# A graph layer on one core: 48 matmuls and 22 splits and comparisons behind the last block, 66 operations more in each of two stretches

## The chip, the core and the metric

The kernel runs on one core of a Trainium2 chip. The metric is the device time of one execution in microseconds: 2484.85 us before the change, the median of two runs (2480.95 and 2488.75).

## What is computed

There are 6250 nodes with 256 features and 206250 edges, sorted by their destination. Each edge has a source, a relation (one of 16) and a weight. Each node is multiplied by the matrix of each relation, each edge takes the row of its source and relation times its weight, the edges of a destination are summed, and the node's own row is added and normalised:

```
transformed = jnp.einsum('ni,rio->rno', h, weight)
msg = transformed[rel_type, src] * norm
out = jax.ops.segment_sum(msg, dst, num_segments=h.shape[0])
x = _layernorm(x + out, axis=-1)
```

## The kernel before

The nodes are cut into 49 blocks of 128 (`NB`), a block into four parts of 32 nodes (`GROUPS`, `GN`). The kernel turns the sum around: it first sums, for each node and relation, the weighted rows of the sources, and multiplies with the matrices after that. A part's edges lie in up to 10 tiles of 128 edges; with the four tiles that two parts share a block has 44 steps (`plan`, `length`), 35 in block 0 and 43 in block 1.

One step, on all engines:

- GpSimd (POOL) gathers the 128 source rows of a tile from HBM into `rows` with one indirect DMA (`gather`, L557), 32 to 35 a block, one block ahead of its use. Before it reuses a row buffer it waits for the step that read it (`buffer_left`).
- VectorE (DVE) makes the tile's selection matrix `spread`: a comparison of `iota`, which lies in PSUM, with each edge's key, times the edge's weight (L786). It goes into one of 11 to 17 buffers (`spread`, or the free room of `below` and `w_raw`), so DVE may be up to 17 steps ahead.
- TensorE (PE) multiplies `rows` with `spread` in fp32, in two halves of 128 features, and sums in `ps_a` (L983). In the trace a fp32 matmul is two records.
- When a part is complete, ScalarE (ACT) copies its sums out of `ps_a` into `a_hi`, rounded to fp32r, four steps later in its own row (L857), and DVE takes the rest, `a_lo`, nine steps later (`lower_part`, L752). PE may open the part after next only when that is done.
- From step 8 on PE also multiplies the block before with the relation matrices, spread over the block's steps: `a_hi` with both parts of `w_parts` at once (512 columns, L942) and `a_lo` with the upper part (256 columns, L944), both in fp32r, into `ps_z`.
- At step 10 DVE and ACT normalise the block before that (`normalise`, L730 to L742, and L881), and SyncE (SP) stores its rows and loads the next own rows (L522, L523).

Once a block the edges of a later block are brought in, turned on PE (L926), copied by ACT (L835) and made into keys on DVE (`keys`, L702 to L720). In block 0 the 16 relation matrices are also split into an upper and a lower part (ACT L868, DVE L775). Each engine's order is the order of its own loop (`blocks` calls `tile_block` for k = 0 to 50); semaphores tie the engines together. `col_iota` is read once, at the start, to fill `iota`.

Behind the last block DVE normalises block 48, SP stores it with two DMAs (L527, L528) and every engine reads a flag and leaves (`uncounted`, L1004); the loops behind that flag are not run with these inputs.

Of the kernel before, what the change touches and what calls it, by code (L numbers as in the profile page):

```python
# [46 lines left out]
P = 128  # L47
# [40 lines left out]
def build(nc, x, src, dst, rel, norm, weight, out):  # L88
# [111 lines left out]
    with ExitStack() as ctx:  # L200
# [8 lines left out]
        def sem(name):  # L209
            return ctx.enter_context(nc.semaphore(name))  # L210
# [121 lines left out]


        general_weights_in = sem("general_weights_in")
        constants_made = sem("constants_made")
        acc_filled = sem("acc_filled")
        general_started = sem("general_started")
# [130 lines left out]
            return rows_in[pair(row)], upto[b, row]  # L468

        def fast_sync(sp):
            def load_edges(b):
# [138 lines left out]
        def fast_vector(dve):  # L612
# [83 lines left out]
            def keys(b):  # L696

                k = b % SLOTS

                dve.wait_ge(edges_copied, b + 1)  # L700
                m = meta[:, k, :, :]
                dve.tensor_copy(idx[:, k, :], m[:, 0, :]).then_inc(keys_made, 1)  # L702
                dve.wait_ge(blocks_counted, b)
                key_done(dve.scalar_tensor_tensor(out=key_a[:, :], in0=m[:, 1, :], scalar=float(R), in1=m[:, 2, :],
                                                  op0=ALU.mult, op1=ALU.add))
                base = block_base[:, b:b + 1]
                key_done(dve.scalar_tensor_tensor(out=key_all[:, :], in0=key_a[:, :], scalar=base,
                                                  in1=win_base[:, 0:BT], op0=ALU.subtract, op1=ALU.subtract))

                key_done(dve.scalar_tensor_tensor(out=key[:, k, BT:BT + GROUPS],  # L710
                                                  in0=key_a.rearrange("p (s j) -> p s j", j=PT)[:, :, 0], scalar=base,
                                                  in1=win_base[:, BT:BT + GROUPS], op0=ALU.subtract, op1=ALU.subtract))
                if b == 1:

                    dve.wait_ge(tile_counts_copied, 1)
                    key_done(dve.memset(key[:, k, BT:BT + 1], 0.0))
                for s in range(GROUPS):

                    n = GROUPS * (b - 1) + s
                    key_done(dve.scalar_tensor_tensor(out=key[:, k, PT * s:PT * s + PT], in0=tile_no[:, :],  # L720
                                                      scalar=tiles_of[:, n:n + 1], in1=key_all[:, PT * s:PT * s + PT],
                                                      op0=ALU.is_lt, op1=ALU.mult))
                count_keys(BT + GROUPS, win_width, k)
# [33 lines left out]
            def tile_block(b, sums, products, rows_):  # L757
                for t in range(length[b]):
                    n = start_of[b] + t
                    if b == NB - 2 and t == ENDED_AT:  # L760

                        dve.wait_ge(blocks_counted, NB)
                        dve.sem_inc(count_ended, 1)
                    if b == NB - 2 and t == FLAG_AT:
                        dve.wait_ge(flag_steps, 1)
                        dve.tensor_scalar(flag_f[:, :], ps_f[0:1, TOTAL_AT:TOTAL_AT + 1], float(E), None,
                                          ALU.not_equal).then_inc(flag_steps, 1)
                        dve.wait_ge(flag_steps, 2)
                        dve.tensor_copy(flag_i[:, :], flag_f[:, :]).then_inc(flag_steps, 1)
                    if sums:  # L770
                        if b == 0 and t in WEIGHTS_AT:
                            w = WEIGHTS_AT[t]

                            dve.wait_ge(w_upper_made, w + 1)
                            dve.tensor_tensor(w_parts[:, w, :, 1, :], w_raw[:, w % 2, :, :],  # L775
                                              w_parts[:, w, :, 0, :].bitcast(F32), ALU.subtract).then_inc(w_lower_made, 1)
                        for ahead in prepared(b, t, KEYS):
                            keys(ahead)
                        if b == 0 and t in seek:
                            seek[t]()  # L780
                        step = plan[b][t]
                        width = (step.end - step.first) * R

                        if last_user[n] >= 0:
                            dve.wait_ge(tiles_summed, signals(last_user[n]))
                        dve.tensor_scalar(spread_at(n)[:, 0:width], iota[:, 0:width],  # L786
                                          key[:, b % SLOTS, step.column:step.column + 1],
                                          meta[:, b % SLOTS, 3, step.row:step.row + 1],
                                          ALU.is_equal, ALU.mult).then_inc(spreads_made, 1)
                    for part in evacuated_at.get(n - LOWER_LAG, ()):  # L790
                        lower_part(part)
                    if rows_ and t == NORM_AT:
                        normalise(b)
# [15 lines left out]
            seek_samples()  # L809
            seek = {SEEK_ROW: seek_row, SEEK_EDGE: seek_edge, SEEK_TABLE: seek_table, SEEK_COPY: seek_copy}  # L810
            blocks(dve, tile_block)


        def runs(values):
# [4 lines left out]
        def fast_scalar(act):  # L819
# [41 lines left out]
            def tile_block(b, sums, products, rows_):  # L861
                for t in range(length[b]):
                    if sums:
                        if b == 0 and t in WEIGHTS_AT:
                            n = WEIGHTS_AT[t]

                            act.wait_ge(weights_in[n % 2], 16 * (n // 2 + 1))
                            act.activation(w_parts[:, n, :, 0, :], w_raw[:, n % 2, :, :], ACT.Copy).then_inc(  # L868
                                w_upper_made, 1)
                        for ahead in prepared(b, t, CONVERT):  # L870
                            convert_edges(ahead)
                        for ahead in prepared(b, t, COPY):
                            copy_edges(ahead)
                    for part in evacuated_at.get(start_of[b] + t - EVAC_LAG, ()):
                        evacuate(part)
                    if rows_ and t == NORM_AT:
                        if b == 2:

                            act.wait_ge(columns_made, 2)
                        wait(act, variance_steps, b, 2, -2)  # L880
                        act.activation(z_std[:, :], z_mv[:, 1:2], ACT.Sqrt, bias=eps_col[:, :]).then_inc(  # L881
                            deviation_made, 1)
# [2 lines left out]
            copy_edges(0)  # L885
            pack_edges()
            blocks(act, tile_block)

        def fast_tensor(pe):
            def seek_count():  # L890
# [106 lines left out]
            turn_edges(0)  # L997
            seek_count()
            blocks(pe, tile_block)

        def uncounted(eng):

# [210 lines left out]
```

## Time and profile before

| | |
|---|---|
| median of the runs | 2484.85 us (2480.95 to 2488.75) |
| span of the profiled execution | 2053.3 us; the page gives no other time of it |
| median less span | 431.6 us, outside the trace |
| busy, share of the span | PE 95%, PE weight loads 88%, DVE 62%, ACT 13%, POOL 75% |
| mean granted TensorE clock | 0.993 |

The span runs from the first instruction of the core to its last. Times in the rows are counted from its start. "Busy" leaves out semaphores, branches and the issuing of DMAs by a queue; an indirect DMA on POOL counts as busy while POOL works on it. PE's matmuls are pipelined, so the length of one is longer than the distance between two.

### The profile page before, as it was taken

What the parts mean: (1) busy time and instruction counts of PE and PEld (TensorE: products, weight loads), DVE (VectorE), ACT (ScalarE), POOL (GpSimd) and SP (SyncE); (2) the same over time, 40 slices, a digit from 0 to 9 for tenths busy, and PEclk for the clock granted to TensorE, in tenths of its full rate; (3) what the DMA queues carried; (4) which work ended last, traced back from release to release, by engine and by line L of the source; (5) the groups of instructions that cost most, each with busy time, mean ns of one, the idle gap of its engine ahead of it and who ended that gap; (6) DMA issues with size and microseconds to landing.
All of it is one profiled execution on the core that took longest, in us unless ns stands there. A gap on an engine that the chain in (4) does not pass through costs nothing. (4 is left out here: it accounts for less than half of the span.)

```text
span 2053.3 us, 33711 instructions
## 1 busy us (share of the span) xinstructions
PE 1949.3 (95%) x11962; PEld 1813.6 (88%) x11962; DVE 1264.7 (62%) x3579; ACT 272.9 (13%) x557; POOL 1536.3 (75%) x1649
## 2 busy tenths in 40 slices
PE   5899999999999999999999999999999999999998
PEld 4799999998889888998898898888898889988887
DVE  5666666666666666666566656666665656566554
ACT  1211111111111111111111111111111111111110
POOL 7777777777777777777777777777777777777774
PEclk8999999999999999999999999999999999999999
DMA  6544334344444444434344434344433434444332
GB/s 205 150 113 118 114 113 118 114 113 113 118 114 113 113 118 113 114 113 118 113 114 113 117 113 114 112 115 116 114 113 113 119 113 113 113 117 114 112 111 76
DMA packets 107715, 239.00 MB, mean 116 GB/s; under 512 B 31226, under 2 KB 55642, under 8 KB 107482
## 3 DMA queue, kind: packets, MB, share of 16 engines
q0 software_dynamic: 77760, 212.43, 36.6%
q1 hardware_dynamic: 29342, 21.02, 3.5%
q10 hardware_dynamic: 440, 3.32, 0.4%
q8 instruction: 99, 1.62, 0.4%
q14 instruction: 74, 0.61, 0.1%
HBM read 230.23 MB, written 9.72 MB: 117 GB/s over the span
## 5 line engine op out<-in xcount | busy, mean ns | idle before, releaser
L557 POOL DMA_INDIRECT rows<-in_x,idx x1614 | 1528.1, 947 | 491.7 <-issue 330.6
L983 PE MATMUL ps_a<-spread,rows 128*128 128x96 f32 (+7 forms) x5700 | 1066.0, 320 | 61.3 <-DMA rows<-in_x,idx 33.3
L983 PEld LDWEIGHTS ps_a<-spread,rows 128*128 128x128 f32 x5700 | 877.8, 192 | 137.5 <-DVE spread L786 40.7
L942 PE MATMUL ps_z<-w_parts,a_hi 128*128 128x512 f32 x1568 | 803.9, 514 | 1.0 <-DVE a_lo L752 1.0
L752 DVE TENSOR_TENSOR a_lo<-ps_a,a_hi 128x512 fp32r<-128x512 f32 x392 | 251.2, 683 | 487.7 <-ACT a_hi L857 487.7
L786 DVE TENSOR_SCALAR spread<-ps_i,key,meta 128x96 f32<-128x96 f32 (+8 forms) x1415 | 542.4, 449 | 5.5 <-PE ps_a L983 5.5
L944 PE MATMUL ps_z<-w_parts,a_lo 128*128 128x256 f32 x1568 | 439.7, 280 | 0.0
L857 ACT ACTIVATE a_hi<-ps_a 128x512 fp32r<-128x512 f32 x392 | 212.3, 594 | 1230.8 <-PE ps_a L983 1230.8
L942 PEld LDWEIGHTS ps_z<-w_parts,a_hi 128*128 128x128 f32 x1568 | 298.7, 190 | 5.0 <-DVE a_lo L752 1.1
L944 PEld LDWEIGHTS ps_z<-w_parts,a_lo 128*128 128x128 f32 x1568 | 299.1, 191 | 1.8
L983 PE MATMUL ps_a<-w_raw,rows 128*128 128x208 f32 (+7 forms) x1452 | 273.8, 318 | 14.7 <-DMA rows<-in_x,idx 13.2
L983 PE MATMUL ps_a<-below,rows 128*128 128x224 f32 (+7 forms) x1452 | 274.1, 318 | 12.3 <-DMA rows<-in_x,idx 9.9
L983 PEld LDWEIGHTS ps_a<-w_raw,rows 128*128 128x128 f32 x1452 | 222.5, 190 | 34.9 <-DVE spread L786 11.2
L983 PEld LDWEIGHTS ps_a<-below,rows 128*128 128x128 f32 x1452 | 222.5, 190 | 32.7 <-DVE spread L786 9.8
L786 DVE TENSOR_SCALAR below<-ps_i,key,meta 128x96 f32<-128x96 f32 (+7 forms) x363 | 144.9, 448 | 0.0
L786 DVE TENSOR_SCALAR w_raw<-ps_i,key,meta 128x208 f32<-128x208 f32 (+7 forms) x363 | 144.7, 448 | 0.0
L702 DVE CAST idx<-meta 128x40 int32<-128x40 f32 x48 | 14.1, 294 | 203.5 <-ACT meta L835 203.5
L835 ACT ACTIVATE meta<-ps_m 128x160 f32<-128x160 f32 (+1 forms) x49 | 14.8, 303 | 375.9 <-PE ps_m L926 375.9
L720 DVE SCALAR_TENSOR_TENSOR key<-tile_no,tiles_of,key_all 128x10 f32<-128x10 f32 x192 | 44.3, 231 | 6.9
L881 ACT ACTIVATE z_std<-z_mv,eps_col 128x1 f32<-128x1 f32 x49 | 14.4, 295 | 132.8 <-DVE z_mv L736 132.8
L926 PEld LDWEIGHTS ps_m<-ident,raw_f 40*128 40x128 f32 (+1 forms) x147 | 13.0, 141 | 18.1 <-issue 17.1
L826 ACT ACTIVATE raw_f<-raw 40x384 f32<-40x384 int32 (+1 forms) x49 | 25.1, 512 | 7.2 <-DMA raw<-packed 4.8
(75 smaller groups left out, 263.5 us busy)
## 6 DMA issues: line engine op xcount, KB each, us to landing
rows<-in_x,idx POOLq DMA_INDIRECT x1614, 2.8
xr<-in_x SPq DMA_DIRECT2D x48, 128.0 KB
out<-z_rows SPq DMA_DIRECT2D x48, 128.0 KB
w_raw<-in_L_gnn_weight SPq DMA_DIRECT2D x16, 256.0 KB, 3.1
raw<-packed SPq DMA_DIRECT2D x192, 20.0 KB
packed<-in_src ACTq DMA_DIRECT2D x1, 805.7 KB, 6.0
packed<-in_dst ACTq DMA_DIRECT2D x1, 805.7 KB, 7.6
packed<-in_edge_type ACTq DMA_DIRECT2D x1, 805.7 KB, 9.1
```

The lines of the kernel that those rows point to most:

```text
L557: pool.indirect_dma_start(rows[:, row, :], None, x, bass.IndirectOffsetOnAxis(ap=index, axis=0)).then_inc(arrived, 16)
L702: dve.tensor_copy(idx[:, k, :], m[:, 0, :]).then_inc(keys_made, 1)
L720: key_done(dve.scalar_tensor_tensor(out=key[:, k, PT * s:PT * s + PT], in0=tile_no[:, :], scalar=tiles_of[:, n:n + 1], in1=key_all[:, PT * ...
L752: dve.tensor_tensor(a_lo[:, b % 2, h, :, at_g], ps_a[:, g % OPEN, h, 0:nodes * R].rearrange("p (n r) -> p r n", r=R), a_hi[:, b % 2, h, :, ...
L786: dve.tensor_scalar(spread_at(n)[:, 0:width], iota[:, 0:width], key[:, b % SLOTS, step.column:step.column + 1], meta[:, b % SLOTS, 3, step ...
L826: act.activation(raw_f[0:C, :, :], raw[0:C, 0:3, :], ACT.Copy).then_inc(edges_converted, 1)
L835: act.activation(meta[:, k, :, 0:C], ps_m[:, 0:4 * C].rearrange("p (a t) -> p a t", a=4), ACT.Copy).then_inc(edges_copied, 1)
L857: act.activation(a_hi[:, b % 2, h, :, g * GN:g * GN + nodes], ps_a[:, g % OPEN, h, 0:nodes * R].rearrange("p (n r) -> p r n", r=R), ACT.Co ...
L881: act.activation(z_std[:, :], z_mv[:, 1:2], ACT.Sqrt, bias=eps_col[:, :]).then_inc(deviation_made, 1)
L942: pe.matmul(zk, a_hi[:, ak, h, r, :], w_parts[:, r, h, :, :].rearrange("p a f -> p (a f)"), start=n == 0, stop=False, skip_group_check=True)
L944: ins = pe.matmul(zk[:, 0:F], a_lo[:, ak, h, r, :], w_parts[:, r, h, 0, :], start=False, stop=n == KH * R - 1, skip_group_check=True)
L983: ins = pe.matmul(ps_a[:, g % OPEN, h, (begin - zero) * R:(stop - zero) * R], rows[:, step.row, h * P:(h + 1) * P], spread_at(n)[:, (begin ...
```

## The change

Two stretches of blocks get operations whose results nobody reads. In blocks 20, 21 and 22, at each odd step, ACT copies 128x256 of `w_parts` into `col_iota`, scaled by a column; each waits for the one before. In blocks 26, 27 and 28, at each odd step, DVE multiplies 128x256 of `w_parts` with a column and subtracts another 128x256, into `col_iota`; all inputs and the output lie in SBUF. That is 22 operations a block and 66 a stretch.

Behind the last block three groups follow one another. PE waits for the last normalise and does 48 matmuls from `w_parts` into `ps_a`: four of each of eight widths in fp32r, eight with 32 rows and 512 columns in fp32r, each on one of four strips of 32 partitions, and eight of the same in fp32. DVE waits for them and does six comparisons, each waiting for the one before, four more, and four operations of the second stretch's kind. ACT waits for these and does eight copies.

```diff
--- before.py
+++ after.py
@@ -332,6 +332,11 @@
 
 
         general_weights_in = sem("general_weights_in")
+        spare_scaled = sem("spare_scaled")
+        spare_split = sem("spare_split")
+        ending_products = sem("ending_products")
+        ending_split = sem("ending_split")
+        ending_scaled = sem("ending_scaled")
         constants_made = sem("constants_made")
         acc_filled = sem("acc_filled")
         general_started = sem("general_started")
@@ -469,6 +474,9 @@
 
 
 
+        SCALED_IN, SPLIT_IN = (20, 21, 22), (26, 27, 28)
+        SIZES = (96, 128, 192, 208, 224, 240, 256, 512)
+
         def fast_sync(sp):
             def load_edges(b):
 
@@ -776,6 +784,13 @@
                                               w_parts[:, w, :, 0, :].bitcast(F32), ALU.subtract).then_inc(w_lower_made, 1)
                         for ahead in prepared(b, t, KEYS):
                             keys(ahead)
+                        if b in SPLIT_IN and t % 2:
+                            dve.wait_ge(spare_scaled, len(SCALED_IN) * length[2] // 2)
+                            if (b, t) != (SPLIT_IN[0], 1):
+                                dve.wait_ge(spare_split, length[2] // 2 * (b - SPLIT_IN[0]) + t // 2)
+                            dve.scalar_tensor_tensor(out=col_iota[:, 0:F], in0=w_parts[:, 1, 0, 0, :].bitcast(F32),
+                                                     scalar=eps_col[:, :], in1=w_parts[:, 2, 0, 0, :].bitcast(F32),
+                                                     op0=ALU.mult, op1=ALU.subtract).then_inc(spare_split, 1)
                         if b == 0 and t in seek:
                             seek[t]()
                         step = plan[b][t]
@@ -809,6 +824,23 @@
             seek_samples()
             seek = {SEEK_ROW: seek_row, SEEK_EDGE: seek_edge, SEEK_TABLE: seek_table, SEEK_COPY: seek_copy}
             blocks(dve, tile_block)
+            dve.wait_ge(ending_products, 4 * len(SIZES) + 16)
+            pure = a_lo[:, 0, :, :, :].rearrange("p h r n -> p (h r n)")
+            for n, (many, size) in enumerate(((2, 208), (2, 224), (3, 208), (1, 224), (2, 304), (5, 208))):
+                dve.tensor_tensor(pure[:, 0:many * size].rearrange("p (m c) -> p m c", m=many),
+                                  iota[:, 0:size].unsqueeze(1).broadcast_to([P, many, size]),
+                                  key[:, 0, 0:many].unsqueeze(2).broadcast_to([P, many, size]),
+                                  ALU.is_equal).then_inc(ending_split, 1)
+                dve.wait_ge(ending_split, n + 1)
+            for n in range(4):
+                dve.tensor_scalar(pure[:, 2048 + 304 * n:2048 + 304 * n + 208], iota[:, 0:208], key[:, 0, n:n + 1], None,
+                                  ALU.is_equal).then_inc(ending_split, 1)
+            dve.wait_ge(ending_split, 10)
+            for n in range(4):
+                dve.scalar_tensor_tensor(out=a_lo[:, 1, 0, 2 * n:2 * n + 2, :], in0=rows[:, n, :].rearrange(
+                    "p (a f) -> p a f", a=2), scalar=eps_col[:, :], in1=a_hi[:, 1, 0, 2 * n:2 * n + 2, :].bitcast(F32),
+                    op0=ALU.mult, op1=ALU.subtract).then_inc(ending_split, 1)
+            dve.wait_ge(ending_split, 14)
 
 
         def runs(values):
@@ -871,6 +903,11 @@
                             convert_edges(ahead)
                         for ahead in prepared(b, t, COPY):
                             copy_edges(ahead)
+                        if b in SCALED_IN and t % 2:
+                            if (b, t) != (SCALED_IN[0], 1):
+                                act.wait_ge(spare_scaled, length[2] // 2 * (b - SCALED_IN[0]) + t // 2)
+                            act.activation(col_iota[:, 0:F], w_parts[:, 1, 0, 0, :].bitcast(F32), ACT.Copy,
+                                           scale=eps_col[:, 0:1]).then_inc(spare_scaled, 1)
                     for part in evacuated_at.get(start_of[b] + t - EVAC_LAG, ()):
                         evacuate(part)
                     if rows_ and t == NORM_AT:
@@ -885,6 +922,14 @@
             copy_edges(0)
             pack_edges()
             blocks(act, tile_block)
+            act.wait_ge(ending_split, 14)
+            for n in range(4):
+                act.activation(a_hi[:, 1, 0, 2 * n:2 * n + 2, :], rows[:, n, :].rearrange("p (a f) -> p a f", a=2),
+                               ACT.Copy, scale=eps_col[:, 0:1]).then_inc(ending_scaled, 1)
+            for n in range(4):
+                act.activation(a_hi[:, 1, 1, 2 * n:2 * n + 2, :], rows[:, n, :].rearrange("p (a f) -> p a f", a=2),
+                               ACT.Copy).then_inc(ending_scaled, 1)
+            act.wait_ge(ending_scaled, 8)
 
         def fast_tensor(pe):
             def seek_count():
@@ -997,6 +1042,22 @@
             turn_edges(0)
             seek_count()
             blocks(pe, tile_block)
+            pe.wait_ge(rows_normalised, NB)
+            for n, size in enumerate(SIZES):
+                for k in range(4):
+                    pe.matmul(ps_a[:, n % OPEN, k % KH, 0:size], w_parts[:, n, 0, k % 2, 0:P],
+                              w_parts[:, n, 1, :, :].rearrange("p a f -> p (a f)")[:, 0:size],
+                              start=True, stop=True).then_inc(ending_products, 1)
+            for k in range(8):
+                at = slice(32 * (k % 4), 32 * (k % 4) + 32)
+                pe.matmul(ps_a[:, k % 4 // 2, k % 2, :], w_parts[at, 3, 0, 0, 0:P],
+                          w_parts[at, 4, 1, :, :].rearrange("p a f -> p (a f)"),
+                          start=True, stop=True).then_inc(ending_products, 1)
+            for k in range(8):
+                at = slice(32 * (k % 4), 32 * (k % 4) + 32)
+                pe.matmul(ps_a[:, k % 4 // 2, k % 2, :], w_parts[at, 3, 0, 0, 0:P].bitcast(F32),
+                          w_parts[at, 4, 1, :, :].rearrange("p a f -> p (a f)").bitcast(F32),
+                          start=True, stop=True).then_inc(ending_products, 1)
 
         def uncounted(eng):
```

How the rows of the engines read before and after, in three pieces. First TensorE behind the last product, up to the flag, before:

```order
L942 MATMUL ps_z<-w_parts,a_hi 128x512
L944 MATMUL ps_z<-w_parts,a_lo 128x256
L1004 TENSOR_LOAD flag_i
L1004 ISA x2
L1192 COMPARE_AND_BRANCH
```

and after the change (L987 and L989 are the products, L1048 to L1058 the new matmuls):

```order
L989 MATMUL ps_z<-w_parts,a_lo 128x256
L1048 MATMUL ps_a<-w_parts 128x96 x4
L1048 MATMUL ps_a<-w_parts 128x128 x4
L1048 MATMUL ps_a<-w_parts 128x192 x4
L1048 MATMUL ps_a<-w_parts 128x208 x4
L1048 MATMUL ps_a<-w_parts 128x224 x4
L1048 MATMUL ps_a<-w_parts 128x240 x4
L1048 MATMUL ps_a<-w_parts 128x256 x4
L1048 MATMUL ps_a<-w_parts 128x512 x4
L1053 MATMUL ps_a<-w_parts 128x512 x8
L1058 MATMUL ps_a<-w_parts 128x512 x8
L1065 TENSOR_LOAD flag_i
```

All 48 stand between the last product and the reading of the flag; nothing of the older work moves.

Second VectorE behind the last block, before (L742 is the end of the normalise):

```order
L738 RECIPROCAL z_rstd<-z_std 128x1
L742 TENSOR_SCALAR z_rows<-z_rows,z_mv,z_rstd 128x256
L1004 TENSOR_LOAD flag_i
L1004 ISA x2
L1180 COMPARE_AND_BRANCH
```

and after (L750 is that end, L830 to L840 are new):

```order
L750 TENSOR_SCALAR z_rows<-z_rows,z_mv,z_rstd 128x256
L830 TENSOR_TENSOR a_lo<-ps_i,key 128x416
L830 TENSOR_TENSOR a_lo<-ps_i,key 128x448
L830 TENSOR_TENSOR a_lo<-ps_i,key 128x624
L830 TENSOR_TENSOR a_lo<-ps_i,key 128x224
L830 TENSOR_TENSOR a_lo<-ps_i,key 128x608
L830 TENSOR_TENSOR a_lo<-ps_i,key 128x1040
L836 TENSOR_SCALAR a_lo<-ps_i,key 128x208 x4
L840 SCALAR_TENSOR_TENSOR a_lo<-rows,eps_col,a_hi 128x256 x4
L1065 TENSOR_LOAD flag_i
```

DVE reads its flag only behind the fourteen new operations, which wait for PE.

Third VectorE at the beginning of block 26, before (L786 makes a step's selection matrix, L752 is the low half of a part):

```order
L786 TENSOR_SCALAR spread<-ps_i,key,meta 128x80
L786 TENSOR_SCALAR spread<-ps_i,key,meta 128x96 x2
L786 TENSOR_SCALAR spread<-ps_i,key,meta 128x160
L786 TENSOR_SCALAR spread<-ps_i,key,meta 128x208 x2
L786 TENSOR_SCALAR spread<-ps_i,key,meta 128x224 x2
L786 TENSOR_SCALAR spread<-ps_i,key,meta 128x240
L786 TENSOR_SCALAR spread<-ps_i,key,meta 128x192
L786 TENSOR_SCALAR below<-ps_i,key,meta 128x144
```

and after (L801 makes the selection matrix, L791 is the new operation, L760 the low half):

```order
L801 TENSOR_SCALAR spread<-ps_i,key,meta 128x80
L801 TENSOR_SCALAR spread<-ps_i,key,meta 128x96
L791 SCALAR_TENSOR_TENSOR col_iota<-w_parts,eps_col 128x256
L801 TENSOR_SCALAR spread<-ps_i,key,meta 128x96
L801 TENSOR_SCALAR spread<-ps_i,key,meta 128x160
L791 SCALAR_TENSOR_TENSOR col_iota<-w_parts,eps_col 128x256
L801 TENSOR_SCALAR spread<-ps_i,key,meta 128x208 x2
L791 SCALAR_TENSOR_TENSOR col_iota<-w_parts,eps_col 128x256
L801 TENSOR_SCALAR spread<-ps_i,key,meta 128x224 x2
L791 SCALAR_TENSOR_TENSOR col_iota<-w_parts,eps_col 128x256
```

A new operation stands ahead of the selection matrix of every odd step; the order of the others stays.

## Rows read from the trace of the kernel before

**Rows 1.** The page: its first line, and the group of the gathers.

```profile
span 2053.3 us, 33711 instructions
...
L557 POOL DMA_INDIRECT rows<-in_x,idx x1614 | 1528.1, 947 | 491.7 <-issue 330.6
```

**Rows 2.** Windows: start:end, length, busy (records) of PE, PEld, DVE, ACT, POOL; clock, DMA.

```profile
200.00:300.00 100.00, 100.00 (x631) 95.05 (x630) 67.72 (x188) 13.55 (x28) 75.62 (x80) 1.00 0.41 116
...
1000.00:1100.00 100.00, 94.97 (x587) 88.02 (x586) 60.77 (x166) 13.54 (x28) 75.63 (x81) 1.00 0.41 115
```

**Rows 3.** Waits, 1000 to 1200 us: total us, times, longest.

```profile
ACT a_hi L857 <- PE ps_a L983: 118.6, 19, 9.9
DVE a_lo L752 <- ACT a_hi L857: 50.9, 14, 4.9
...
DVE idx L702 <- ACT meta L835: 22.6, 5, 5.0
...
ACT z_std L881 <- DVE z_mv L736: 13.0, 5, 2.6
PE ps_a L983 <- DMA rows<-in_x,idx: 8.0, 13, 1.1
```

**Rows 4.** Timeline from 2047.3 us to the end.

```profile
2047.19 0.40 PE L942 MATMUL ps_z<-w_parts,a_hi 128*128 128x512 f32 x1
...
2047.54 0.40 PE L942 MATMUL ps_z<-w_parts,a_hi 128*128 128x512 f32 x1
...
2047.77 0.28 PE L944 MATMUL ps_z<-w_parts,a_lo 128*128 128x256 f32 x1
...
2050.20 0.41 DVE L742 TENSOR_SCALAR z_rows<-z_rows,z_mv,z_rstd 128x256 f32<-128x256 f32 x1
...
2051.03 0.36 SPq L528 DMA_DIRECT2D out<-z_rows  x1
```

**Rows 5.** Groups by line and shape: count, busy us, mean ns, idle before.

```profile
L752 DVE TENSOR_TENSOR a_lo<-ps_a,a_hi 128x512 fp32r<-128x512 f32 x390 | 250.7, 685 | 487.0 <-ACT a_hi L857 487.0
...
L857 ACT ACTIVATE a_hi<-ps_a 128x512 fp32r<-128x512 f32 x390 | 211.8, 595 | 1229.6 <-PE ps_a L983 1229.6
...
L786 DVE TENSOR_SCALAR spread<-ps_i,key,meta 128x208 f32<-128x208 f32 x253 | 113.5, 487 | 0.3 <-PE ps_a L983 0.3
...
L707 DVE SCALAR_TENSOR_TENSOR key_all<-key_a,block_base,win_base 128x40 f32<-128x40 f32 x48 | 12.5, 261 | 2.4
...
L752 DVE TENSOR_TENSOR a_lo<-ps_a,a_hi 128x160 fp32r<-128x160 f32 x2 | 0.6, 320 | 0.7 <-ACT a_hi L857 0.7
...
L857 ACT ACTIVATE a_hi<-ps_a 128x160 fp32r<-128x160 f32 x2 | 0.5, 302 | 1.2 <-PE ps_a L983 1.2
```

**Rows 6.** Timeline, 57.9 to 62 us: start, length, instruction.

```profile
59.27 0.69 DVE L775 TENSOR_TENSOR w_parts<-w_raw,w_parts 128x512 fp32r<-128x512 f32 x1 [1.99 <-ACT w_parts L868]
59.36 1.43 POOL L557 DMA_INDIRECT rows<-in_x,idx  x1 [0.30 <-issue]
...
61.09 0.95 POOL L557 DMA_INDIRECT rows<-in_x,idx  x1 [0.30 <-issue]
```

**Rows 7.** Timeline, 1009.0 to 1011.2 us.

```profile
1009.13 0.41 DVE L742 TENSOR_SCALAR z_rows<-z_rows,z_mv,z_rstd 128x256 f32<-128x256 f32 x1
1009.30 1.06 POOL L557 DMA_INDIRECT rows<-in_x,idx  x1 [0.30 <-PE ps_a L983]
```

**Rows 8.** Timeline, 2016 to 2018.5 us, groups of four records.

```profile
2016.41 0.92 PE L983 MATMUL ps_a<-spread,rows 128*128 128x224 f32 x4
...
2017.86 0.92 PE L983 MATMUL ps_a<-spread,rows 128*128 128x224 f32 x4
```

**Rows 9.** Windows, the same columns: the granted clock stands behind POOL.

```profile
50.00:55.00 5.00, 5.00 (x23) 4.79 (x23) 0.22 (x1) 1.59 (x4) 3.78 (x5) 0.67 0.67 205
...
65.00:70.00 5.00, 5.00 (x29) 4.86 (x29) 3.34 (x7) 1.26 (x3) 3.87 (x4) 0.80 0.68 210
...
2050.00:2053.30 3.30, 0.00 (x0) 0.00 (x0) 0.57 (x2) 0.00 (x0) 0.00 (x0) 0.52 0.12 35
```

## Prediction

> **What bounds the kernel now.** Read the span and the group of the gathers first. GpSimd (POOL) issues 1614 indirect gathers of 128 rows at L557; each takes 947 ns and is followed by an idle of 491.7/1614 = 0.30 us, so POOL spends 1.25 us a gather and 1614 x 1.25 = 2020 us of a span of 2053.3 [rows 1]. Its idle is written down partly to "issue", partly to TensorE, but it is the same 0.30 us either way: POOL never stands still for anything. A busy share of 75% hides an engine that is full from start to end.
>
> Then the windows by stretch. From 200 to 300 us TensorE (PE) is busy 100% and does 631 matmul records; from 1000 to 1100 us it is at 95% and does 587, while POOL does 80 and 81 gathers [rows 2]. So PE alone could go about 7% faster than POOL feeds it: early it works off a lead that POOL built up, later it walks behind POOL. The waits of 1000 to 1200 us say the same: PE waits for gathered rows (8.0 us), VectorE (DVE) sits 50.9 us before the low halves (L752) and 22.6 us before the next keys, ScalarE (ACT) 118.6 us before the copies of L857 [rows 3]. In the middle, then, only time taken from POOL reaches the end. Last the end itself: behind the last gather the work is a chain, last product at 2047.77, normalise ending at 2050.61, two output DMAs and the exit to 2053.3 [rows 1, 4]. Whatever is put behind it counts in full.
>
> **The change part by part, first the two stretches.** ACT gets 66 copies of 128x256 in blocks 20 to 22, 22 a block. By 595 ns for 512 columns and 302 for 160 [rows 5] one is 0.83 ns a column, 0.38 us for 256, so 8.4 us a block. They wait only for each other, stand ahead of the next copy of L857 in ACT's row, and that copy waits for PE: of 200 us ACT spends 118.6 in this wait [rows 3], 24 us a block. Cost 0; with no such idle a late L857 would hold PE at the part after next.
>
> DVE gets 66 three-operand operations (SCALAR_TENSOR_TENSOR) of 128x256 in blocks 26 to 28. L707 is the same operation on 40 columns: 261 ns; with 1.04 ns a column (685 against 320 ns for 512 and 160 columns, L752) 256 columns are 0.49 us alone [rows 5], some 0.42 in a row of others. That is 9.2 us a block. DVE's idle before L752 and the keys is 73.5 us of 200, 15 us of a block of 41 (33 gathers of 1.25), so it fits. If it did not, PE would fall behind by a few us and win them back at 7% a block in the twenty blocks that follow. Cost on DVE's own account: 0.
>
> What does not hide is what these operations do to POOL. Both inputs and the output lie in SBUF. Only L775, in block 0, shows a wide operation of that kind: DVE's 0.69 us from 59.27 ends at 59.96, 0.60 after a gather began, and that gather takes 1.43 us, 0.48 more than the usual 0.95; the next starts 1.73 later [rows 6]. The last step of the normalise (L742), from SBUF to SBUF, does it too: it ends 0.24 after a gather's start and that gather takes 1.06, 0.11 more [rows 7]. Both say: about 0.12 us after its start a gather needs something that the DVE operation holds until its end. So it is a matter of meeting: 256 columns pass in 0.27 us, POOL's moment comes every 1.25 us, chance 0.21, mean rest 0.13: 0.03 us an operation, 2 us for 66. Lower bound 0 (all miss; nothing here can speed POOL up), upper bound 66 x 0.27 = 18 us (all meet at the worst moment). I take 2, since the two engines run at unrelated paces.
>
> The Trainium skill ("SBUF — State Buffer", Who interferes with whom) says that a DVE instruction with two SBUF inputs contends with a GpSimd instruction that reads SBUF, and that the second to issue fully blocks until the first finishes. Read strictly, any overlap would block, which makes the 66 cost up to 66 x 0.49 = 32 us; the two gathers above wait for the first's end as it says, but only from a point inside the gather.
>
> **Then the tail.** PE waits for the last normalise, DVE for all 48 matmuls, ACT for all of DVE's, so three lengths add.
>
> PE: 32 matmuls of fp32r, four each of 96 to 512 columns. The kernel's fp32r products are 256 and 512 columns: a pair starts every 0.35 us [rows 4], 0.46 ns a column, 0.12 and 0.235 us. Its narrower matmuls are fp32: two groups of 224 columns start 1.45 us apart with two pairs between [rows 8], so 1.45 - 0.70 = 0.75 us for two matmuls (four records), 1.67 ns a column. The 24 below 256 columns (4 x 1088) are in no row: 24 x 0.12 = 2.9 us at the fp32r pace, 7.3 at the fp32 pace. The width speaks for one row and the type for the other; I take the middle, 5.1. With 0.5 and 0.9 for 256 and 512 columns: 6.5. Eight of 32 rows in fp32r: 8 x 0.235 = 1.9; eight in fp32: 8 x 512 x 1.67 ns = 6.8. If four ran side by side these were 0.5 and 1.7; in every row here matmuls follow one another, so I take 8.7. Sum 15.2, bounds 6.5 and 17.4 at full clock. The clock: behind the last product it fell to 1.2 GHz (0.52 from 2050.0 on), and where PE worked again after a pause, at 50 and 65 us, the mean of 0.67 and 0.80 over 5 us is half clock for 3.3 and 2 us [rows 9]. That loses 1 to 2 us: 17.2. At half clock throughout the upper bound is 35.
>
> The Trainium skill ("TensorE: Matmul & The Clock Gate", Part 3: Packing small matmuls) gives 3.07 times for four matmuls of 32 rows and 512 columns in different row strips. No row here shows it; by it 8.7 is an estimated 2.8 us and the whole 6 us less.
>
> DVE: six comparisons over 416 to 1040 elements, 3360 in all, each waiting for the one before. By L752, 0.15 + 1.04 ns a column: 6 x 0.15 + 3.5 = 4.4, with the hops 4.6. Four of 208 columns (L786, 487 ns alone): 1.8. Four of 256: 1.8. Sum 8.2; bounds 7 and 9. ACT: eight of 256, 8 x 0.36 = 2.9; bounds 2.5 and 3.2. Three hops between engines, 0.1 together.
>
> The end: now 2.7 us lie between the normalise and 2053.3, which hold the output DMAs and the exit [rows 1, 4]. These DMAs run under the new tail; what stays is the exit, 1.6 of at most 1.9 us behind the last DMA issue (2051.39). Sum: 17.2 + 8.2 + 2.9 + 0.1 + 1.6 - 2.7 = 27.3, with POOL's 2: 29.3 us. The profiled execution has a span of 2053.3; the median of the runs is 2484.85, 431.6 us more, which lie outside the span and which I leave as they are. So 2484.85 + 29.3 = 2514 us, 1.2% more. By the bounds: 2484.85 + 6.5 + 7 + 2.5 + 0.1 + 1.6 - 2.7 = 2500, and with 35, 9, 3.2 and 18: 2549.
>
> **The rivals.**
> Rival 1, the cheap tail: narrow fp32r at the pace of wide, four row strips at once, the clock still up, no meeting with POOL. It gives 2500. For it: 0.46 ns a column in the products. Against: the clock row of the end and L775.
> Rival 2, slower by over 2%: POOL pays for every operation. If each of the 66 meets a gather as L775's did, with 0.48 us, POOL ends 32 us later and the time is 2484.85 + 27.3 + 32 = 2544, 2.4% more. It decides from (49.7 - 27.3)/66 = 0.34 us an operation on. For it: POOL has no slack at all, so nothing absorbs it. Against: 256 columns, not 512; and 81 gathers stand in the 100 us from 1000 on, the full number, although a normalise with its L742 comes every 40 us there (five in 200 us) [rows 2, 3].
> Rival 3, the change does not show: the tail goes under what lies outside the span (431.6 us). It gives 2485 to 2490. Nothing in the profile speaks for it but that this time is not in view.
>
> **How the numbers follow.** My own case 0.69 (2505 to 2530), rival 1 0.20, rival 2 0.07, rival 3 0.04. The runs before lie 4 us to either side of their median, so the range is 2496 to 2537: from rival 1 less that scatter to the forecast with half of the two upper bounds; rival 2 is left out. About 2% (49.7 us) is what a measurement of this kernel can tell from no change: slower beyond that is rival 2 and a little of my own upper end, 0.09; faster needs a gain that I find nowhere, 0.02; within 2%: 0.89.
>
> **What would show it.** Right: in the span after, the normalise of the last block ends at about 2052.5, PE's 48 take 13 to 20 us, DVE's 14 about 8, ACT's 8 about 3; POOL's gathers keep 1.25 us except a handful in blocks 26 to 28, where records of 1.0 to 1.2 us stand beside the new DVE operation; ACT's copies cost its idle alone. Wrong: PE's gaps in blocks 26 to 28 filled by waits for DVE; a POOL row there with dozens of long gathers (rival 2); tail matmuls that start in fours at once (rival 1); a span that grew but a time that did not (rival 3).

## The result, and the profile after

The changed kernel takes 2504.36 us (2503.78 to 2504.93) where the kernel before took 2484.85: a ratio of 1.0082, 95% interval 1.0059 to 1.0105; by the medians it is 19.5 us more. That is within 2%, inside the range, and 10 us below the forecast. Of all the executions reported here one, of the kernel with three memsets below, took 7776.76 us where its five others took 2533 to 2540, and its ratio leaves it out.

One thing must be said ahead of all readings. The trace of before that the prediction read, with a span of 2053.3 us, is not one of the executions that are timed: every timed run here whose span is on record, of this kernel and of all others, has a span 1.7 to 1.9 us below its time (2502.1 for 2503.78 in the run shown next), so 431.6 us do not "lie outside the span". A later trace of the kernel before, in the first experiment, has 2490.3 us.

The page of the changed kernel, its first line and its gathers, against [rows 1]:

```profile
span 2502.1 us, 34044 instructions
...
L565 POOL DMA_INDIRECT rows<-in_x,idx x1614 | 1533.1, 950 | 886.7 <-issue 410.0
```

The gathers are as long as before (950 against 947 ns), but POOL now idles 886.7 us and not 491.7. Whom it waits for stands in the waits of the whole span (total, times, longest):

```profile
ACT a_hi L889 <- PE ps_a L1028: 1135.3, 144, 15.5
...
POOL rows L565 <- issue: 411.0, 1258, 14.2
...
POOL rows L565 <- PE ps_a L1028: 370.8, 287, 4.2
...
PEld ps_a L1028 <- issue: 282.8, 406, 9.2
PE ps_a L1028 <- issue: 189.7, 344, 8.9
```

POOL waits 370.8 us for TensorE (PE) to leave the row buffers, 287 times and 1.3 us on average, where its idle was 0.30 us a gather in [rows 1]. PE itself stands still for "issue", for nothing that the profile shows. One caution: this trace and all later ones hold 12000 to 13400 semaphore updates and 6600 to 7800 landings of DMAs; the trace of [rows 1] holds 36887 and 30000. A wait whose update is missing is also put down to "issue", so a wait of PE for gathered rows, 8.0 us in 200 in [rows 3], need not show by its name here. The windows, in the columns of [rows 2]; the last is in the stretch with the new VectorE (DVE) operation:

```profile
200.00:300.00 100.00, 88.04 (x493) 78.66 (x493) 51.17 (x140) 10.69 (x22) 62.71 (x67) 0.95 0.33 95
1000.00:1100.00 100.00, 85.69 (x499) 75.25 (x498) 51.05 (x141) 22.96 (x48) 63.42 (x68) 1.00 0.33 96
1380.00:1480.00 100.00, 84.44 (x491) 75.37 (x490) 68.86 (x186) 10.69 (x22) 63.31 (x66) 0.98 0.33 94
```

About 490 to 500 matmul records and 67 gathers a 100 us, where [rows 2] has 631 or 587 and 80. DVE is busy 68.9 of 100 us in its stretch instead of 51, and ScalarE (ACT) 23 in its own instead of 11: the new work is there, and the pace beside it is that of the other stretches.

The tail, from the last normalise to the end of the span; it answers to [rows 4]:

```profile
2481.11 0.41 DVE L750 TENSOR_SCALAR z_rows<-z_rows,z_mv,z_rstd 128x256 f32<-128x256 f32 x1
...
2481.58 5.95 PE L1048 MATMUL ps_a<-w_parts 128*128 128x96 f32 x32 [2.62 <-DVE z_rows L750]
...
2487.46 0.75 PE L1053 MATMUL ps_a<-w_parts 32*128 32x512 f32 x8
...
2488.03 1.90 PE L1058 MATMUL ps_a<-w_parts 32*128 32x512 f32 x16
...
2490.07 4.62 DVE L830 TENSOR_TENSOR a_lo<-ps_i,key 128x416 fp32r<-128x416 f32 x6 [8.54 <-PE ps_a L1058]
2494.72 1.46 DVE L836 TENSOR_SCALAR a_lo<-ps_i,key 128x208 fp32r<-128x208 f32 x4
2496.21 1.67 DVE L840 SCALAR_TENSOR_TENSOR a_lo<-rows,eps_col,a_hi 128x256 fp32r<-128x256 f32 x4
2497.92 1.70 ACT L927 ACTIVATE a_hi<-rows,eps_col 128x256 fp32r<-128x256 f32 x4 [17.04 <-DVE a_lo L840]
2499.53 1.32 ACT L930 ACTIVATE a_hi<-rows 128x256 fp32r<-128x256 f32 x4
```

PE 8.5 us (to DVE's start), DVE 7.8, ACT 2.9, and 1.25 to the end at 2502.1: 20.6 us behind the normalise, where 2.7 lay before. By these rows the tail costs 17.9 of the 19.5 us. The granted clock (the column behind POOL) fell, as at [rows 9], to 1.2 GHz, and came back under the new matmuls:

```profile
2482.00:2485.00 3.00, 3.00 (x20) 3.00 (x19) 0.00 (x0) 0.00 (x0) 0.00 (x0) 0.66 0.13 39
2485.00:2488.00 3.00, 3.00 (x20) 2.52 (x23) 0.00 (x0) 0.00 (x0) 0.00 (x0) 0.78 0.02 5
```

### The profile page after: what moved, and what is told of

It is laid out like the page before. It is cut to its first block, busy times and chain, and to the rows that moved or that the text cites. A ratio compares the mean times of both kernels' runs of the same rounds, so it can differ in the third digit from the quotient of the medians.

```text
span 2502.1 us, 34044 instructions
## 1 busy us (share of the span) xinstructions
PE 2139.8 (86%) x12018; PEld 1907.2 (76%) x12018; DVE 1300.8 (52%) x3659; ACT 307.6 (12%) x631; POOL 1541.3 (62%) x1649
## 4 chain that ended last, share of the span: by engine, by line
PE 72%; issue 13%; DVE 6%; another core or an unknown queue 6%; ACT 1%; DMA 1%; SPq 1%; ACTq 0%
PE ps_a L1028 49%; PE ps_z L987 15%; PE ps_z L989 7%; DVE a_lo L760 2%; DVE spread L801 2%; ACT a_hi L889 1%; PE ps_m L971 1%; DMA packed<-pad_i 0%; DVE w_raw L801 0%; DVE below L801 0%; SPq L485 0%; SPq L486 0%; DVE w_parts L783 0%; PE ps_a L1048 0%
## 5 line engine op out<-in xcount | busy, mean ns | idle before, releaser
L565 POOL DMA_INDIRECT rows<-in_x,idx x1614 | 1533.1, 950 | 886.7 <-issue 410.0
L1028 PE MATMUL ps_a<-spread,rows 128*128 128x96 f32 (+7 forms) x5700 | 1137.1, 329 | 169.6 <-issue 130.2
L1028 PEld LDWEIGHTS ps_a<-spread,rows 128*128 128x128 f32 x5700 | 919.4, 200 | 287.1 <-issue 199.9
L987 PE MATMUL ps_z<-w_parts,a_hi 128*128 128x512 f32 x1568 | 830.2, 531 | 71.7 <-issue 42.3
L760 DVE TENSOR_TENSOR a_lo<-ps_a,a_hi 128x512 fp32r<-128x512 f32 x392 | 251.5, 684 | 731.6 <-ACT a_hi L889 389.2
L801 DVE TENSOR_SCALAR spread<-ps_i,key,meta 128x96 f32<-128x96 f32 (+8 forms) x1415 | 546.7, 448 | 39.9 <-remote 22.2
L989 PE MATMUL ps_z<-w_parts,a_lo 128*128 128x256 f32 x1568 | 458.3, 292 | 26.1 <-issue 25.4
L987 PEld LDWEIGHTS ps_z<-w_parts,a_hi 128*128 128x128 f32 x1568 | 314.8, 201 | 86.3 <-issue 46.2
L989 PEld LDWEIGHTS ps_z<-w_parts,a_lo 128*128 128x128 f32 x1568 | 314.9, 201 | 60.8 <-issue 57.9
L1028 PE MATMUL ps_a<-below,rows 128*128 128x224 f32 (+7 forms) x1452 | 295.3, 327 | 39.5 <-issue 37.5
L1028 PE MATMUL ps_a<-w_raw,rows 128*128 128x208 f32 (+7 forms) x1452 | 286.5, 324 | 24.4 <-issue 22.1
L801 DVE TENSOR_SCALAR below<-ps_i,key,meta 128x96 f32<-128x96 f32 (+7 forms) x363 | 145.6, 447 | 6.2 <-remote 4.1
L801 DVE TENSOR_SCALAR w_raw<-ps_i,key,meta 128x208 f32<-128x208 f32 (+7 forms) x363 | 145.1, 447 | 3.6 <-remote 2.5
L909 ACT ACTIVATE col_iota<-w_parts,eps_col 128x256 f32<-128x256 f32 x66 | 33.6, 508 | 1.5
L791 DVE SCALAR_TENSOR_TENSOR col_iota<-w_parts,eps_col 128x256 f32<-128x256 f32 x66 | 31.5, 477 | 0.0
```

The lines of the kernel that those rows point to most:

```text
L565: pool.indirect_dma_start(rows[:, row, :], None, x, bass.IndirectOffsetOnAxis(ap=index, axis=0)).then_inc(arrived, 16)
L760: dve.tensor_tensor(a_lo[:, b % 2, h, :, at_g], ps_a[:, g % OPEN, h, 0:nodes * R].rearrange("p (n r) -> p r n", r=R), a_hi[:, b % 2, h, :, ...
L791: dve.scalar_tensor_tensor(out=col_iota[:, 0:F], in0=w_parts[:, 1, 0, 0, :].bitcast(F32), scalar=eps_col[:, :], in1=w_parts[:, 2, 0, 0, :] ...
L909: act.activation(col_iota[:, 0:F], w_parts[:, 1, 0, 0, :].bitcast(F32), ACT.Copy, scale=eps_col[:, 0:1]).then_inc(spare_scaled, 1)
L987: pe.matmul(zk, a_hi[:, ak, h, r, :], w_parts[:, r, h, :, :].rearrange("p a f -> p (a f)"), start=n == 0, stop=False, skip_group_check=True)
L989: ins = pe.matmul(zk[:, 0:F], a_lo[:, ak, h, r, :], w_parts[:, r, h, 0, :], start=False, stop=n == KH * R - 1, skip_group_check=True)
```

## Experiments

**The kernel before, again** (unchanged).

> The kernel before, unchanged, to get the trace of an execution whose time is known. Theory A (the trace of before shows what is timed; 431 us lie outside the span): a span near 2053 us, the gathers 1.25 us apart throughout. Theory B (the timed executions are not like that trace: the engines stand still for about 430 us inside the span, in pieces put down to issue, as in the trace of the changed kernel): a span of 2478 to 2488 us, less than 3 us below the time, gathers with some 100 to 200 gaps over 2 us, PE idle 250 us and more. Time against before: 1.000 by both.

Ratio 0.9995 (0.9985 to 1.0004). Its traced run took 2492.03 us with a span of 2490.3. Page and waits:

```profile
span 2490.3 us, 33711 instructions
...
L557 POOL DMA_INDIRECT rows<-in_x,idx x1614 | 1527.0, 946 | 896.2 <-issue 416.6
```

```profile
POOL rows L557 <- PE ps_a L983: 379.0, 310, 3.9
```

What PE's standing still looks like, on its timeline:

```profile
1009.15 0.19 PEld L983 LDWEIGHTS ps_a<-below,rows 128*128 128x128 f32 x1 [1.13 <-issue]
1009.16 0.39 PE L983 MATMUL ps_a<-below,rows 128*128 128x160 f32 x1 [0.44 <-issue]
1009.26 0.19 PEld L942 LDWEIGHTS ps_z<-w_parts,a_hi 128*128 128x128 f32 x1
...
1009.88 0.40 PE L942 MATMUL ps_z<-w_parts,a_hi 128*128 128x512 f32 x1 [0.32 <-issue]
1010.58 0.19 PEld L944 LDWEIGHTS ps_z<-w_parts,a_lo 128*128 128x128 f32 x1 [1.13 <-issue]
```

Instructions that carry no wait for a semaphore come 0.3 to 1.1 us apart. In the first trace of before not one weight load without a wait came 0.42 us or more after the last; here 447 of 11962 do, in some 160 clusters of about 2 us, and together they come 314 us later than at 0.19 us a load. The granted clock falls behind such a cluster, not ahead of it, as the windows around this one show (columns of [rows 9]):

```profile
1008.00:1012.40 4.40, 2.32 (x10) 1.30 (x10) 0.82 (x3) 0.00 (x0) 2.84 (x3) 1.00 0.38 109
1012.40:1015.80 3.40, 3.09 (x10) 2.46 (x9) 1.60 (x4) 1.48 (x3) 0.87 (x1) 0.50 0.12 39
```

In this trace 43 of the 45 falls of the clock come within 7 us of the start of a cluster; the others are the first of the span and the one at its end. Theory B holds in its mechanism: in the timed executions that were traced POOL runs ahead and waits for PE. POOL has 104 gaps over 2 us and PE is idle for 363 us, as expected; the span is 2 us above the 2478 to 2488 expected.

**The tail alone.**

```diff
-        SCALED_IN, SPLIT_IN = (20, 21, 22), (26, 27, 28)
+        SCALED_IN, SPLIT_IN = (), ()
```

> Only the tail of the change, no operations in the two stretches. From the trace of the changed kernel: 20.6 us from the end of the last normalise to the end of the span, where before had 2.7, so both theories expect 17.9 us more than before, a ratio of 1.0072, and PE's 48 matmuls in 8.4 us. If the stretches cost the rest of the 19.5 us measured, this is 1.6 us faster than the changed kernel.

Ratio 1.0066 (1.0052 to 1.008): 16.4 us, interval 12.9 to 19.9, which holds the 17.9. Here the matmuls fell into a stretch of full clock; the timeline, and a window in the columns of [rows 9]:

```profile
2491.53 4.34 PE L1048 MATMUL ps_a<-w_parts 128*128 128x96 f32 x32 [2.62 <-DVE z_rows L750]
...
2495.80 0.76 PE L1053 MATMUL ps_a<-w_parts 32*128 32x512 f32 x8
...
2496.37 1.91 PE L1058 MATMUL ps_a<-w_parts 32*128 32x512 f32 x16
...
2498.41 4.62 DVE L830 TENSOR_TENSOR a_lo<-ps_i,key 128x416 fp32r<-128x416 f32 x6 [6.93 <-PE ps_a L1058]
```

```profile
2491.50:2498.50 7.00, 6.75 (x56) 5.01 (x56) 0.09 (x1) 0.00 (x0) 0.00 (x0) 1.00 0.07 19
```

PE's part took 6.9 us instead of 8.5: the half clock cost 1.6. The 28 matmuls of 96 to 256 columns start 0.11 to 0.12 us apart whatever their width (three of them 0.13 to 0.15), and those of 512 0.23.

**The two stretches alone** (the change without what it puts behind `blocks` on PE, DVE and ACT).

> Only the 66 copies on ACT and the 66 operations on DVE, no tail. Theory A (POOL paces all, each meeting of a new DVE operation with a gather is paid): 2 us, a ratio of 1.0008. Theory B (POOL has idle of its own in timed executions): 0, 1.0000. About 10 of the 66 meet a gather, 1.9 us of longer gathers in all, by both.

Ratio 1.0009 (1.0000 to 1.0018): 2.2 us, 0 to 4.5. 11 gathers of the stretch were over 0.96 us, 1.8 us longer in all. The time alone does not tell the theories apart; the next runs do.

**The DVE operation in 44 blocks.**

```diff
-        SCALED_IN, SPLIT_IN = (20, 21, 22), (26, 27, 28)
+        SCALED_IN, SPLIT_IN = (), tuple(range(3, 47))
...
-                            dve.wait_ge(spare_scaled, len(SCALED_IN) * length[2] // 2)
```

> The DVE operation of the second stretch at each odd step of blocks 3 to 46 (968 instead of 66), no ACT copies, no tail. The gathers get longer by some 28 us in all by both theories. Theory A: the time grows by 25 to 30 us, 1.010 to 1.012. Theory B: POOL's lengthening goes into its idle, and DVE has room: 0 to 8 us, 1.000 to 1.003.

Ratio 1.0044 (1.0031 to 1.0058): 10.9 us, between the two. The gathers grew, by somewhat less than the 28 us expected: 119 of them to over 0.96 us, 21.5 us in all (page):

```profile
L565 POOL DMA_INDIRECT rows<-in_x,idx x1614 | 1548.4, 959 | 875.4 <-issue 409.1
```

**The same with one input in PSUM.**

```diff
-                            dve.scalar_tensor_tensor(out=col_iota[:, 0:F], in0=w_parts[:, 1, 0, 0, :].bitcast(F32),
+                            dve.scalar_tensor_tensor(out=col_iota[:, 0:F], in0=iota[:, 0:F],
```

> As the run with the DVE operation in blocks 3 to 46, but its first input comes from iota in PSUM instead of w_parts in SBUF, so that only one input lies in SBUF; as many operations, as long. Theory L (what the 968 cost, 1.0044, is the lengthening of the gathers, 21.5 us in all): the long gathers go and the time is 1.000 to 1.001 of before. Rival D (the cost is DVE's time or the number of its instructions): long gathers go and the time stays at 1.003 to 1.006.

Ratio 1.0042 (1.0026 to 1.0057). The long gathers of those blocks went from 119 to 3, 0.07 us in all (page: 1530.8 us instead of 1548.4):

```profile
L565 POOL DMA_INDIRECT rows<-in_x,idx x1614 | 1530.8, 948 | 932.8 <-issue 418.8
```

The time did not change: 10.6 us (6.6 to 14.4) against 10.9 (7.7 to 14.4), each measured against the kernel before on its own chip. So two inputs in SBUF do lengthen gathers, 21.5 us in all, and no cost of this shows in the time within those intervals; most of the 10.9 us has another cause.

**968 memsets of one column instead.**

```diff
-                            dve.scalar_tensor_tensor(out=col_iota[:, 0:F], in0=w_parts[:, 1, 0, 0, :].bitcast(F32),
-                                                     scalar=eps_col[:, :], in1=w_parts[:, 2, 0, 0, :].bitcast(F32),
-                                                     op0=ALU.mult, op1=ALU.subtract).then_inc(spare_split, 1)
+                            dve.memset(col_iota[:, 0:1], 0.0).then_inc(spare_split, 1)
```

> In place of the DVE operation of blocks 3 to 46 a memset of one column, as many instructions with the same waits, 0.06 us each. Theory L and a rival by DVE's time: 0, 1.000 to 1.001. Rival N (every further instruction costs, whatever it does): 1.003 to 1.006.

Ratio 1.0034 (1.0022 to 1.0046): 8.6 us. A memset takes 0.059 us, an eighth of the 0.47 of the wide operation, and the time is nearly the same, as rival N expects.

**One strip instead of four.**

```diff
-                at = slice(32 * (k % 4), 32 * (k % 4) + 32)
+                at = slice(0, 32)
```

(in both loops, with the tail alone)

> The tail alone, with all sixteen matmuls of 32 rows on the first strip of 32 partitions instead of four strips in turn. Theory S (they ran side by side because the strips differ: 4 starts within 15 ns, rounds 0.34 and 0.43 us apart): one after the other, eight of fp32r in 1.8 us or more, the eight of fp32 in 6.9, PE's 48 longer by 6 us. Rival (32 rows alone make them cheap): as before, 0.7 and 1.7 us. The result of the kernel does not depend on these.

One run, 2550.86 us on a chip where the kernel before takes 2522.79. Timeline, and a window in the columns of [rows 9]:

```profile
2522.70 2.10 PE L1053 MATMUL ps_a<-w_parts 32*128 32x512 f32 x8
...
2524.64 12.48 PE L1058 MATMUL ps_a<-w_parts 32*128 32x512 f32 x16
```

```profile
2530.00:2537.00 7.00, 7.00 (x9) 2.32 (x7) 0.00 (x0) 0.00 (x0) 0.00 (x0) 0.50 0.00 0
```

The eight of fp32r start 0.23 us apart and take 2.1 us instead of 0.75; the records of the eight of fp32 start 0.43 apart at first and 0.85 after the clock fell to 1.2 GHz, 12.5 us instead of 1.9. Theory S holds: they run side by side because the strips differ.

**More work for PE.**

```diff
                           start=n == 0, stop=False, skip_group_check=True)
+                if n % 2:
+                    pe.matmul(zk[:, 0:F], a_lo[:, ak, h, r, :], w_parts[:, r, h, 0, :],
+                              start=False, stop=False, skip_group_check=True)
```

> The kernel before with one more matmul of 256 columns in every second product, 16 a block and 784 in all, 0.12 us each; the low halves' product is added twice for half of the relations and halves. Theory A (POOL paces, as in the trace given of before: PE has 2.5 us to spare a block): 16 x 0.12 = 1.9 us fit, so 0 to 5 us, 1.000 to 1.002. Theory B (in timed executions PE paces and POOL waits): 784 x 0.12 = 94 us, 1.035 to 1.040.

Ratio 1.0093 (1.0075 to 1.0111): 23.5 us, neither. The mean granted clock rose with it, from 0.935 (13 runs of before on that chip) to 0.960 (four runs). Time times clock rose from 2522.8 x 0.935 = 2359 to 2546.9 x 0.960 = 2445, 86 us, as much as the work put in (784 x 0.11). The kernel before gives 2353 and 2359 on the two other chips, and the runs without further work for PE, between 2334 and 2377. It reads as if PE did the whole work and won most of it back by standing at half clock less; that is argued from means, not shown, and why the clock should rise stays open.

**Three memsets, and ACT instead of DVE.**

```diff
+                            dve.memset(col_iota[:, 0:1], 0.0)
+                            dve.memset(col_iota[:, 1:2], 0.0)
-                            dve.memset(col_iota[:, 0:1], 0.0).then_inc(spare_split, 1)
+                            dve.memset(col_iota[:, 2:3], 0.0).then_inc(spare_split, 1)
```

> Three memsets of one column instead of one at each odd step of blocks 3 to 46, 2904 further instructions on DVE, 0.2 us of its time a step pair. Theory N (each further instruction on DVE costs about 9 ns, whatever it does: 8.5 us for 968 memsets, about as much for 968 wide operations): 23 to 28 us, 1.009 to 1.011. Rival (the 8.5 us come from the wait that each of the 968 carries, not from the instruction): as with one memset, 1.003 to 1.005.

```diff
-        SCALED_IN, SPLIT_IN = (20, 21, 22), (26, 27, 28)
+        SCALED_IN, SPLIT_IN = tuple(range(3, 47)), ()
...
-                            act.activation(col_iota[:, 0:F], w_parts[:, 1, 0, 0, :].bitcast(F32), ACT.Copy,
-                                           scale=eps_col[:, 0:1]).then_inc(spare_scaled, 1)
+                            act.activation(col_iota[:, 0:1], ones[:, :], ACT.Copy).then_inc(spare_scaled, 1)
```

> At each odd step of blocks 3 to 46 a copy of one column on ACT instead, 968 of some 0.3 us, nothing on DVE. If further instructions cost on any engine: 1.003 to 1.005. If they cost because DVE's row gets longer in front of PE: 0, 0.999 to 1.001, since ACT waits for PE half of the time.

1.0183 (1.0167 to 1.0200), 45.6 us, for three memsets, more than forecast; 1.005 (1.0035 to 1.0065), 12.5 us, for ACT, which had ample idle. It is not the wait alone, which is one for three memsets as for one, and not DVE's row alone: what the runs have in common is that the time grows with the number of instructions. By the pages' counts against 33711:

| run | further instructions | further time, us (interval) | ns each |
|---|---|---|---|
| two stretches | 197 | 2.2 (0 to 4.5) | 11 |
| DVE, two inputs in SBUF | 968 | 10.9 (7.7 to 14.4) | 11 |
| DVE, one input in PSUM | 968 | 10.6 (6.6 to 14.4) | 11 |
| DVE, one memset | 968 | 8.6 (5.6 to 11.6) | 9 |
| ACT, one column | 968 | 12.5 (8.7 to 16.2) | 13 |
| DVE, three memsets | 2904 | 45.6 (41.6 to 49.8) | 16 |
| PE, 784 matmuls and their loads | 1568 | 23.5 (18.9 to 28.0) | 15 |

It is not one price. One memset costs 6 to 12 ns by its interval and three cost 14 to 17 each, which do not overlap. PE's row is no price of an instruction at all, since its matmuls are 86 us of work.

Nor is it more of the standing still of the first experiment. With three memsets 415 weight loads come late in the sense used there, with the copies on ACT 421, and in the kernel before on the same chip 442 (the next run). The mean granted clock is lower in both, 0.932 and 0.933 against 0.947, but with one memset it is as before, 0.935. The cause of the cost stays open.

> The kernel before once more, for a trace on the same chip as the two others: time 1.000, PE pacing, POOL a block ahead of it.

2492.11 us, and the waits are those of the first repetition: POOL waits for PE 309 times, 384.5 us in all.

## Why the prediction came out as it did

**What bounds the kernel: wrong for what is timed.** "POOL never stands still for anything" is true of the trace that was read, where none of POOL's 1614 idle times is over 0.5 us, and of no timed execution that was traced: in the kernel before and in the changed kernel POOL waits 371 to 385 us for PE [against rows 1 to 3]. The step that failed is the one at the end of the sum, "431.6 us more, which lie outside the span and which I leave as they are". A difference of a sixth between span and median was a sign that the trace and the times were not of one kind. That the time came into the range all the same is luck as far as this step goes: the wrong bound did no harm, because the tail adds in full whichever engine paces the middle and only 2 us were forecast for the stretches. The range's upper end, 2537, is some us above what the bounds that it names give: half of what they add to the terms taken (35 for 17.2, 18 for 2) is 17 us, or 2531.

**The stretches: right size, its reason not borne out.** ACT's copies took 0.51 us, not 0.38 (L909, scaled by a column), DVE's operations 0.48, within the 0.42 to 0.49 forecast; both hid within the interval of the run of the stretches alone (0 to 4.5 us). The meeting with the gathers happens as worked out from two rows: forecast 14 meetings and 2 us, found 10 and 1.9. One of them:

```profile
1361.18 0.47 DVE L791 SCALAR_TENSOR_TENSOR col_iota<-w_parts,eps_col 128x256 f32<-128x256 f32 x1
1361.20 1.28 POOL L565 DMA_INDIRECT rows<-in_x,idx  x1 [0.30 <-issue]
```

DVE ends 0.45 us after the gather's start, and the gather is 0.33 longer than 0.95: again the moment 0.12 us in. In the run with 968 operations the moment can be put to every gather: 794 overlap an operation in time, 118 of them are long, and all of these have an operation running 0.12 us after their start; of the 589 that overlap one at another time only, none is long. The condition is needed and not enough: 87 more gathers meet it and are not long. But POOL has idle, so this does not reach the end. The 2.2 us measured (0 to 4.5) may be nothing, and fit 197 instructions at 11 ns as well, which is the reading that the run with a PSUM input leaves. The Trainium skill ("SBUF — State Buffer", Who interferes with whom) names two SBUF inputs as a condition of the contention; 119 long gathers with them against 3 without agree. That any overlap would block does not hold: 118 of 794.

**The tail: right in its place, too dear by 9.4 us.** 17.9 us against 27.3. DVE (7.8 against 8.2) and the exit (1.25 against 1.6) came nearly as worked out. ACT's 2.9 came by two errors that cancel: four copies scaled by a column took 1.70 us and four plain ones 1.32, where 1.44 was forecast for each four. The term that was mis-sized is PE's: 8.5 us against 17.2. "The width speaks for one row and the type for the other; I take the middle" put 5.1 us on the 24 narrow matmuls; they keep the 0.11 us of the wide ones, 2.7 us at full clock. "In every row here matmuls follow one another, so I take 8.7" put the sixteen of 32 rows one behind the other; on four strips they run four at a time and took 2.5. The clock cost 1.6 us of the 2 forecast. The Trainium skill ("TensorE: Matmul & The Clock Gate", Part 3: Packing small matmuls), whose 3.07 times the prediction set aside, is borne out: eight of fp32r took 2.10 us on one strip and 0.75 on four, 2.8 times. For fp32 an estimate from the steps at full clock, sixteen of 0.43 us on one strip or 6.9 us, against 1.9 on four, gives 3.6.

**The rivals.** Rival 1 had the tail right but for the clock: its 2500 is nearer (4 us) than the forecast (10). Rival 2 fell: 21.5 us of longer gathers did not show in the time. Rival 3 fell with the belief that anything lay outside the span.

## What to carry to other kernels

Set the span of a trace against the times before reading a bound from it; if they are far apart, the trace shows another execution, and an engine that looks full in it may be the one that waits. Work behind the last block adds in full and can be summed from rows, but an operation that no row shows deserves both bounds and not the middle: here both low ends were true. A cost too small for its interval is found by putting in many of the thing: here 968 operations showed that what 66 seemed to cost does not come from the gathers, and one column cost nearly as much as 256.

## What was not expected of the hardware

- The same program was traced once with a span of 2053 us and otherwise took 2481 to 2496 us on two chips and 2518 to 2530 on a third. The difference that the traces show is PE standing still between instructions that carry no wait, in some 160 clusters, with a mean granted clock of 0.948 instead of 0.993. What makes it stand still stays open. An untested rival is the recording itself: every timed execution has a span and a clock on record, and the trace of 2053 us holds three times as many semaphore updates as the others, so it was not recorded in the same way, or not with the same losses.
- Each further instruction on DVE or ACT costs 9 to 16 ns of the whole, although both engines have idle. 431.6 us over 33711 instructions would be 12.8, but the clusters, which hold 314 us of it, do not grow with further instructions (415 to 442 late weight loads), so the two are not shown to be one cost.
- With 32-row matmuls on one strip the granted clock fell to 1.2 GHz (0.50) and stayed there while PE was busy without a break (7.00 of 7 us).
- A matmul of fp32r with 96 columns takes as long from start to start as one of 256, 0.11 us, each with its own weight load and at full clock.
